# Four rearrangements of one two-layer transformer kernel: a joined pipeline, a folded query/key weight, an earlier weight rounding, and transposes by DMA

## The chip, the cores and the metric

The kernel runs on one Trainium2 chip, on all 8 of its cores. Core c works alone on sequence c of the batch (2048 tokens of width 1024); the cores exchange nothing. The metric is the device time of the slowest core in microseconds. A core has five engines, each with its own instruction queue: TensorE (PE), VectorE (DVE), ScalarE (ACT), GpSimd (POOL) and SyncE (SP), and 16 DMA engines that all queues share. In this kernel every order is written out by hand, and every wait is a semaphore wait in front of one instruction.

## The reference, cut to what is computed

```python
# layer 0, attention: gated delta rule          (x: 2048 x 1024 per core)
xn = rmsnorm(x)
q, k, v = silu(causal_conv4(xn @ q_w.T)), silu(...k_w...), silu(...v_w...)     # 16 heads, 64 / 64 / 128
S = S*exp(g_t); S += k_t outer (v_t - k_t S)*beta_t; o_t = q_t S               # scan over tokens
o = o * rsqrt(mean(o*o) + 1e-5) * o_norm_w * silu(xn @ g_w.T)                 # per head
x = layernorm(x + (o @ o_proj_w.T) @ out_proj_w.T)
# layer 0, ffn
xh = x @ Hadamard(1024);  xq = 4-bit rounding of xh, one scale per token
wq = ternary(weight), threshold 0.5 * mean|row|, times mean|row|
x = layernorm(x + xq @ wq.T)
# layer 1, attention over a window of 257 tokens
q, k, v = x @ Wq + bq, x @ Wk + bk, x @ Wv + bv
x = layernorm(x + softmax(q @ k.T / 32, |i-j| <= 128) @ v)
# layer 1, ffn: w = clip(round(w / mean|w|), -1, 1) * mean|w|; activations rounded to 8 bits, one scale per token
x = layernorm(x + bitlinear(silu(bitlinear(x, w_gate)) * bitlinear(x, w_up), w_down))   # 1024 -> 4096 -> 1024
```

## The kernel before, in words

All work goes by 16 blocks of 128 tokens (NT = 16). Stages follow each other, and between two of them every engine waits for the end of all engines of the stage ahead (`stage_over`):

- **pa** (to about 395 us): load x and the weights, RMS norm, projections to q, k and v, the causal convolution (DVE, line 476, with ACT lines 371 to 385 ahead and behind it), 32 column groups.
- **ps** (to about 1210 us): the chunked scan. POOL also casts later weights to bf16 in DRAM.
- **mb** (to about 1955 us): output projections and the Hadamard ffn as a software pipeline over blocks. `mb_tensor`, `mb_act`, `mb_vector`, `mb_sync` and `mb_pool` each hold one engine's order. Step s handles block s-1 in `OT` (transposes of o), `OP` (o_proj, line 1327) and `OU` (out_proj, line 1280), block s-2 in `X2` (transposes), `H` (Hadamard), `XQ` and `F` (ternary ffn weight, all line 1280 or 1273), and block s-4 in `X3` (transposes of the layer's result).
  Ahead of the first step stands a prologue: the ffn weight (`ffw`, 4 MB) is read twice by SP, its absolute row means are summed on PE, and it is rounded to ternary on DVE (lines 1442 to 1454).
  Between the steps run 96 pieces (128x1024 f32) of the gate, up and down weights of layer 1: POOL loads a piece into one of three buffers `wr` (line 1211), compares it with a negative threshold (line 1227), DVE compares it with the positive one and subtracts (line 1200, `signs`), POOL stores the result as fp8 (line 1215) and only then loads the next piece into a free buffer. Six pieces belong to one step.
- **pc** (to about 2146 us): queries, keys and values of layer 1 in four groups of 512 tokens (`x3t` is read back from DRAM; lines 1640 and 1650 are the matmuls), stored to DRAM.
- **at** (to the end): local attention and the BitNet ffn per block: scores, probabilities, gate and up (line 1819), 32 transposes of the hidden row h per block on PE (line 1834, `h_transposes`) with four ACT copies out of PSUM into the single buffer `hT`, and down (line 1844).

## Time and profile before

| | |
|---|---|
| device time, three runs | 3023.99, 3067.32, 3140.47 us; median 3067.32 |
| profiled execution, first to last instruction on the slowest core (7) | 3033.0 us |
| the eight cores in that execution | 2966.4 to 3033.0 us |
| busy on core 7 | PE 2342.1 us (77%), DVE 1659.8 (55%), ACT 1300.4 (43%), POOL 646.3 (21%) |
| granted TensorE clock, mean of the span | 0.83 to 0.86 over the cores |

The profile has one execution's span and states no separate device time for it; the span is 1.1% under the median of the three runs and 0.3% over the lowest. Times in the rows are microseconds unless marked ns. A chain of waits is read backwards from the last instruction: each piece is what the next one waited for, "issue" is time in which the engine waited for nothing that the profile shows. Matmul durations overlap each other, so distances between starts say more than sums of durations.

### The profile page before, as it was taken

How to read it: one execution, taken by the hardware profiler on the slowest of the kernel's cores; microseconds unless marked ns; L12 is line 12 of the kernel's file. 1: busy time of each engine (PE TensorE's matmuls, PEld its weight loads, DVE VectorE, ACT ScalarE, POOL GpSimd, SP SyncE). 2: the span in 40 equal slices, each digit the busy share in tenths (PEclk: the TensorE clock that was granted, in tenths of full speed). 3: DMA queues.
4: the chain of work that ended last, by engine and by line, in shares of the span. 5: the costliest groups of instructions: out<-in, count | busy, mean ns of one | idle time of the engine just before them, and what ended most of it. 6: DMA issues, size and time to landing. Idle time of an engine off the chain costs nothing.

```text
span 3033.0 us, 57523 instructions; the slowest of 8 cores (2966.4 to 3033.0 us)
## 1 busy us (share of the span) xinstructions
PE 2342.1 (77%) x21858; PEld 1329.9 (44%) x21858; DVE 1659.8 (55%) x2144; ACT 1300.4 (43%) x1771; POOL 646.3 (21%) x416
## 2 busy tenths in 40 slices
PE   0499768888888887236655666499689999999997
PEld 0344345555655565134433444244344444444443
DVE  0399955555656555367776677422355555544442
ACT  0677746666767676112222222111144443433332
POOL 0000023131313130177666666200000000000000
PEclk9999977767787776667787777799799999988887
DMA  9511154637464543754454444282201011001000
GB/s 177 169 74 70 70 117 113 166 103 179 115 166 128 158 112 125 226 192 156 148 160 132 140 149 147 98 294 98 93 15 42 22 42 40 24 22 35 8 14 14
DMA packets 150264, 330.21 MB, mean 109 GB/s; under 512 B 79344, under 2 KB 80752, under 8 KB 140400
## 3 DMA queue, kind: packets, MB, share of 16 engines
q1 hardware_dynamic: 114992, 153.44, 16.8%
q0 software_dynamic: 28096, 122.77, 14.7%
q10 hardware_dynamic: 6912, 50.33, 5.0%
q8 instruction: 184, 3.01, 0.4%
q14 instruction: 80, 0.66, 0.1%
HBM read 272.76 MB, written 92.60 MB: 120 GB/s over the span
## 4 chain that ended last, share of the span: by engine, by line
PE 51%; DVE 19%; issue 10%; DMA 6%; POOL 5%; ACT 4%; SPq 3%; DVEq 0%; ACTq 0%; POOLq 0%
PE banks L1819 12%; PE banks L1844 8%; DVE cv_sb L476 7%; POOL wb_sb L1227 4%; PE banks L1640 4%; PE banks L726 4%; PE banks L749 4%; PE banks L1280 3%; SPq L283 3%; PE banks L1650 2%; PE banks L842 2%; PE banks L840 2%; DMA r_sb<-ffw 2%; DMA wr_sb<-wu 1%; PE banks L735 1%
## 5 line engine op out<-in xcount | busy, mean ns | idle before, releaser
L1227 POOL TENSOR_SCALAR wb_sb<-wr_sb,thr_sb 128x1024 bf16<-128x1024 f32 x96 | 317.6, 3308 | 86.7 <-DVE thr_sb L1440 45.7
L679 POOL TENSOR_TENSOR es_sb<-e_sb,c_strict_sb 128x2048 f32<-128x2048 f32 x16 | 72.3, 4519 | 934.0 <-ACT e_sb L936 934.0
L1819 PE MATMUL banks<-tg_sb,xqT_sb 128*128 128x512 fp8e4 x1024 | 263.1, 404 | 9.3 <-ACT g_sb L1912 8.8
L1819 PE MATMUL banks<-tu_sb,xqT_sb 128*128 128x512 fp8e4 x1024 | 261.1, 401 | 0.0
L1844 PE MATMUL banks<-td_sb,hT_sb 128*128 128x512 fp8e4 x1024 | 251.9, 410 | 1.4 <-ACT hT_sb L1924 1.4
L476 DVE SCALAR_TENSOR_TENSOR cv_sb<-pre_sb,convs_sb,cv_sb 128x2048 f32<-128x2048 f32 x96 | 225.7, 2351 | 13.4 <-ACT cv_sb L378 3.6
L1759 POOL DMA_DIRECT2D y<-y_sb x16 | 8.5, 534 | 1053.1 <-DVE sm_sb L1965 927.3
L2008 DVE SCALAR_TENSOR_TENSOR h_sb<-banks,xs_sb,g_sb 128x512 bf16<-128x512 f32 x128 | 95.3, 750 | 240.4 <-ACT g_sb L1912 114.2
L1200 DVE SCALAR_TENSOR_TENSOR w_sb<-wr_sb,thr_sb,wb_sb 128x1024 fp8e4<-128x1024 f32 x96 | 147.2, 1550 | 55.4 <-POOL wb_sb L1227 54.4
L1844 PEld LDWEIGHTS banks<-td_sb,hT_sb 128*128 128x128 bf16 x1024 | 105.6, 104 | 138.2 <-issue 79.6
L1819 PEld LDWEIGHTS banks<-tu_sb,xqT_sb 128*128 128x128 bf16 x1024 | 104.7, 102 | 135.3 <-issue 61.8
L1819 PEld LDWEIGHTS banks<-tg_sb,xqT_sb 128*128 128x128 bf16 x1024 | 100.7, 103 | 124.6 <-issue 64.4
L749 PE MATMUL banks<-gw_sb,xnb_sb 128*128 128x512 bf16 x512 | 140.1, 423 | 13.1 <-DVE vb_sb L1076 10.0
L1912 ACT ACTIVATE g_sb<-banks,xs_sb 128x512 bf16<-128x512 f32 x128 | 86.8, 690 | 144.9 <-PE banks L1819 130.4
L1029 DVE TENSOR_TENSOR pl_sb<-pl_sb,banks 128x512 bf16<-128x512 bf16 x128 | 83.7, 681 | 99.6 <-PE banks L726 99.5
L1273 PE MATMUL banks<-c_ident_bf_sb,x_sb 128*128 128x128 bf16 x256 | 27.5, 273 | 120.0 <-DVE x_sb L1487 66.9
L1327 PE MATMUL banks<-oT_sb,opw_sb 128*128 128x128 bf16 x2048 | 118.8, 221 | 1.3 <-ACT oT_sb L1392 1.3
L1327 PEld LDWEIGHTS banks<-oT_sb,opw_sb 128*128 128x128 bf16 x2048 | 117.5, 99 | 5.1 <-issue 1.6
L1400 ACT ACTIVATE yq_sb<-banks,hq_sb 128x512 f32<-128x512 f32 x32 | 20.3, 685 | 225.0 <-DVE hq_sb L1530 214.0
L345 PE MATMUL banks<-xnf_sb,vw_sb 128*128 128x512 bf16 x512 | 112.6, 379 | 3.3 <-ACT pre_sb L371 3.3
L1280 PE MATMUL banks<-hpm_sb,x2f_sb 128*128 128x512 fp8e4 x256 | 84.6, 504 | 36.9 <-DVE r_sb L1496 36.9
L322 PE MATMUL banks<-c_ident_bf_sb,xk_sb 128*128 128x128 bf16 x128 | 16.2, 306 | 110.0 <-DVE xk_sb L441 110.0
(281 smaller groups left out, 4881.3 us busy)
## 6 DMA issues: line engine op xcount, KB each, us to landing
wf_sb<-wg ACTq DMA_DIRECT2D x16, 1024.0 KB, 7.2
wf_sb<-wu ACTq DMA_DIRECT2D x16, 1024.0 KB, 6.9
wf_sb<-wd ACTq DMA_DIRECT2D x16, 1024.0 KB, 5.9
wr_sb<-wg POOLq DMA_DIRECT2D x32, 512.0 KB, 4.7
wr_sb<-wu POOLq DMA_DIRECT2D x32, 512.0 KB, 4.9
wr_sb<-wd POOLq DMA_DIRECT2D x32, 512.0 KB, 4.6
xt_sb<-xtok SPq DMA_DIRECT2D x16, 512.0 KB, 4.4
s_v<-post_sb SPq DMA_DIRECT2D x16, 512.0 KB, 2.6
```

The lines of the kernel that those rows point to most:

```text
L345: mm = T_.matmul(pb[bank], qkvw_t[w][:, o:o + 128], xv[:, 4 * n:4 * n + 4, k, :], start=(k == 0), stop=(k == NCH - 1))
L476: V.scalar_tensor_tensor(cv, pre[:, i:i + T], convs_t[:, jj * 4 + i:jj * 4 + i + 1], cv, OP.mult, OP.add).then_inc(*ve.done("cv", jj))
L726: mm = T_.matmul(bank(*f)[ps_, hs(q)], lhsT, rhs, start=True, stop=True)
L749: mm = T_.matmul(bank("G", a, n), xnb_t[a % 2][:, hs(k, 128)], gw_t[:, o:o + 512], start=(k == 0), stop=(k == NCH - 1))
L1200: V.scalar_tensor_tensor(w8_t[i % 3], wr_t[i % 3], thr_t[:, w:w + 1], wb_t[i % 2], OP.is_gt, OP.subtract, saturate=False).then_inc(*VE["mb ...
L1227: G.tensor_scalar(wb_t[i % 2], wr_t[i % 3], thr_t[:, 3 + w:4 + w], None, OP.is_lt).then_inc(*wcut.done(i))
L1280: mm = T_.matmul(pb[bank], xT[:, k * 128:(k + 1) * 128], w[:, o:o + 512], start=(k == 0), stop=(k == nk - 1))
L1327: mm = T_.matmul(pb[2 + half][:, jj * 128:(jj + 1) * 128], opw_t[:, k * 1024 + j * 128:k * 1024 + j * 128 + 128], oT_t[c % 2][:, k * 128:( ...
L1640: mm = T_.matmul(pb[pc_bank(tt, 8 * w + j)], w1_t[n][:, k * 1024 + j * 128:k * 1024 + j * 128 + 128], x3[:, :, k, :], start=(k == 0), stop ...
L1819: mm = T_.matmul(pb[bank], xqT_t[c % 2][:, k * 128:(k + 1) * 128], t[:, o:o + 512], start=(k == 0), stop=(k == NCH - 1))
L1844: mm = T_.matmul(pb[4 + half], hT_t[:, k * 128:(k + 1) * 128], td_t[:, o:o + 512], start=(k == 0), stop=(k == 31))
L2008: V.scalar_tensor_tensor(h, pb[2 + n % 2], xs_t[c % 2][:, 4:5], g_t[n % 2], OP.mult, OP.mult).then_inc(*ve.done("h", c, n))
```

## The change

1. The stage pc is gone. Its value projection `V` and what is left of query and key (`T`) become a third part of the mb pipeline, for block s-3. mb now has 18 steps, and its results go to DRAM block by block.
2. Wq Wk^T is multiplied once at the start of mb (`wa`, 128 matmuls of 128x512, plus 128 matmuls two columns wide for the bias terms). The key projection is gone: `T` is x times that matrix, and the scores take x itself as keys. at has 8 matmuls two columns wide more per block, and three small DVE operations in `softmax_in`.
3. The ffn weight's means and rounding are done in pa: POOL loads each of 8 pieces twice, ACT takes absolute values with an accumulated sum in column groups 4 to 11, and rounds and signs in groups 15 to 22. The result goes to DRAM in bf16 and comes back by one transposing DMA of 1024x1024.
4. A weight piece of layer 1 is now scaled and rounded in place by DVE (line 1562) and turned into a sign by ACT (line 1489); POOL issues only the DMAs. Buffers: three `wr`, two `w8`. The reload of a buffer is issued behind the store of the piece that was in it.
5. o, x3 and h are transposed by DMAs that SP issues (128x2048, 128x1024, and 4 of 128x1024 per block); the PE transposes `OT`, `X3` and `h_transposes` and their ACT copies are gone.
6. In ps, POOL issues 16 casts instead of 24, and loads Wq and Wk transposed after the last gate matmul. The weights of layer 1's ffn are loaded for at in three lots, while the last mb steps run.

The diff, cut to its core:

```diff
 def pa_act(S):
             silu(jj)
+            if FA <= jj < FA + 8:
+                i = jj - FA
+                S.wait_ge(*ldf[i % 3](i))
+                S.activation(xk_t[0], xt_t[i % 3], AF.Abs, accum_out=fs_t[:, i:i + 1]).then_inc(*ac.done("fa", i))
+            if FQ <= jj < FQ + 8:
...
+                S.activation(xt_t[n % 3], xt_t[n % 3], AF.Identity, bias=M23,
+                             scale=fs_t[:, 16 + i:17 + i]).then_inc(*ac.done())
...
+                S.activation(xs_t0[i % 2], xt_t[n % 3], AF.Sign, bias=-M23).then_inc(*ac.done("fq", i))
 def mb_pool(G):
+        for i in range(len(W_TERN)):
+            G.wait_ge(*ac("w8", i))
+            G.dma_start(out=W_DST[W_TERN[i][0]][:, wcols(i)], in_=w8_t[i % 2]).then_inc(*stw8[i % 2].done(i))
+            if i + 3 < len(W_TERN):
+                load(i + 3)
-            G.wait_ge(*ldwr[i % 3](i))
-            G.tensor_scalar(wb_t[i % 2], wr_t[i % 3], thr_t[:, 3 + w:4 + w], None, OP.is_lt).then_inc(*wcut.done(i))
 def mb_sync(Y):
+                Y.dma_start_transpose(out=oT_t[s % 2].rearrange("p (k t) -> p k t", k=16),
+                                      in_=on_t[s % 2]).then_inc(*ld_oT[s % 2].done(s))
...
+                Y.dma_start_transpose(out=x3f_t[b % 2].rearrange("p (k t) -> p k t", k=8),
+                                      in_=x3_t[b % 2]).then_inc(*ld_x3f[b % 2].done(b))
 def mb_tensor(T_):
+        for g in range(16):
+            i, half = g // 2, g % 2
+            for k in range(NCH):
+                mm = T_.matmul(pb[g % 7], wqT_t[:, k * 1024 + i * 128:k * 1024 + i * 128 + 128],
+                               wkT_t[:, k * 1024 + half * 512:k * 1024 + half * 512 + 512],
+                               start=(k == 0), stop=(k == NCH - 1))
...
+            if 0 <= d < NT:
+                T_.wait_ge(*ld_x3f[d % 2](d))
+                for half in range(2):
+                    tok_major(4 + half, x3f_t[d % 2], wv_t, half, ("V", d, half))
+                feat_major(2, wa_t, x3f_t[d % 2], 8, 0, None)
+                feat_major(3, wa_t, x3f_t[d % 2], 8, 4, ("T", d))
 def mb_act(S):
+        def signs(s, n):
+            for i in tern_at(s, n):
+                S.wait_ge(*ve("wy", i))
+                S.activation(w8_t[i % 2], wr_t[i % 3], AF.Sign, bias=-M23, saturate=False).then_inc(*ac.done("w8", i))
 def mb_vector(V):
+        def rounds(s, n):
+            for i in tern_at(s, n):
+                w = W_TERN[i][0]
+                V.wait_ge(*ldwr[i % 3](i))
+                V.tensor_scalar(wr_t[i % 3], wr_t[i % 3], thr_t[:, w:w + 1], M23, OP.mult, OP.add).then_inc(*ve.done("wy", i))
...
+            rounds(s, 1)
+            rounds(s, 2)
 def at_sync(Y):
+                    Y.wait_ge(*ve("hq", s, g))
+                    if s and g == 0:
+                        Y.wait_ge(*pe("D", s - 1, 1))
+                    Y.dma_start_transpose(
+                        out=hT_t[:, g * 1024:(g + 1) * 1024].rearrange("p (k t) -> p k t", k=8),
+                        in_=h_t[s % 2][:, g * 1024:(g + 1) * 1024]).then_inc(*ld_hT.done(s, g))
 def at_tensor(T_):
-        def h_transposes(c, g):
...
         def down(c, half):
-            T_.wait_ge(*ac("hT", c, 3))
+            T_.wait_ge(*ld_hT(c, 3))
```

The order on PE in mb, one step before (`x_sb` with `c_ident_bf_sb` are the transposes `X2` and `X3`, `on_sb` those of o, then `H`, `OP`, `XQ`, `OU`, `F`):

```order
L1273 MATMUL banks<-c_ident_bf_sb,x_sb 128x128 x16
L1273 MATMUL banks<-c_ident_bf_sb,on_sb 128x128 x16
L1280 MATMUL banks<-hpm_sb,x2f_sb 128x512 x16
L1327 MATMUL banks<-oT_sb,opw_sb 128x128 x128
L1273 MATMUL banks<-c_ident_bf_sb,xq_sb 128x128 x8
L1280 MATMUL banks<-outw_sb,y_sb 128x512 x16
L1280 MATMUL banks<-tern_sb,xqf_sb 128x512 x16
```

The same step of the changed kernel on PE:

```order
L1382 MATMUL banks<-c_ident_bf_sb,x_sb 128x128 x8
L1390 MATMUL banks<-hpm_sb,x2f_sb 128x512 x16
L1398 MATMUL banks<-oT_sb,opw_sb 128x128 x128
L1382 MATMUL banks<-c_ident_bf_sb,xq_sb 128x128 x8
L1390 MATMUL banks<-outw_sb,y_sb 128x512 x16
L1390 MATMUL banks<-tern_sb,xqf_sb 128x512 x16
L1390 MATMUL banks<-wv_sb,x3f_sb 128x512 x16
L1398 MATMUL banks<-x3f_sb,wa_sb 128x128 x64
```

24 of the 40 transposes of a step are gone, and `V` (`wv_sb`) and `T` (`wa_sb`) stand at its end.

The order on DVE of the changed kernel, the part of a step in which the weight pieces stand (`wr_sb` are the pieces, `hq_sb` the scale of the 4-bit rounding, `r_sb` with `banks` the residual after `OU` and after `F`):

```order
L1562 TENSOR_SCALAR wr_sb<-wr_sb,thr_sb 128x1024 x2
L1609 TENSOR_REDUCE hq_sb<-banks 128x1
L1612 TENSOR_SCALAR hq_sb<-hq_sb 128x1
L1615 TENSOR_SCALAR hq_sb<-hq_sb 128x1
L1618 RECIPROCAL hq_sb<-hq_sb 128x1
L1620 TENSOR_SCALAR hq_sb<-hq_sb 128x1
L1554 TENSOR_TENSOR gl_sb<-gl_sb,ro_sb 128x2048
L1556 TENSOR_TENSOR on_sb<-on_sb,gl_sb 128x2048
L1628 TENSOR_SCALAR xq_sb<-yq_sb 128x1024
L1562 TENSOR_SCALAR wr_sb<-wr_sb,thr_sb 128x1024 x4
L1635 TENSOR_TENSOR r_sb<-r_sb,banks 128x1024
```

Before, the pieces stood in three pairs (line 1200), apart from each other; now one pair stands ahead of the 4-bit scale and four pieces in a row ahead of the first residual.

## Rows read from the trace of the kernel before

**Rows 1.** The page of the profile, its head.

```profile
span 3033.0 us, 57523 instructions; the slowest of 8 cores (2966.4 to 3033.0 us)
```

**Rows 2.** Windows, core 7: busy us (count) per engine, granted PE clock, DMA.

```profile
1210.00:1305.00 95.00, 22.28 (x36) 8.00 (x34) 42.39 (x62) 10.46 (x10) 9.54 (x10) 0.59 0.66 221
1305.00:1955.00 650.00, 399.34 (x3456) 260.97 (x3456) 450.37 (x540) 153.36 (x213) 419.50 (x282) 0.78 0.44 142
1955.00:2146.00 191.00, 167.28 (x768) 75.38 (x768) 45.97 (x64) 22.01 (x32) 9.19 (x12) 0.93 0.52 185
2146.00:2634.00 488.00, 441.75 (x2472) 218.31 (x2472) 247.16 (x404) 193.45 (x254) 4.28 (x8) 0.96 0.12 41
```

**Rows 3.** Chain of waits, 1205 to 1310 us: start, length, what.

```profile
by line: DMA r_sb<-ffw 43.5%; issue 7.4%; DVE osq_sb L1445 6.3%; DVE opw_sb L1458 6.1%; DMA wr_sb<-wg 4.8%; DVE osq_sb L1450 4.7%; ACT osq_sb L1361 4.1%; DVE yq_sb L1450 3.5%; POOL wb_sb L1227 2.7%; DMA s_o<-o_sb 2.6%; PE banks L842 2.1%; D
...
1286.35 0.71 DVE osq_sb L1452
```

**Rows 4.** Chain of waits, 1640 to 1735 us, two steps of mb.

```profile
by line: POOL wb_sb L1227 21.2%; PE banks L1280 16.2%; issue 15.6%; DMA wr_sb<-wu 8.8%; DMA wr_sb<-wd 8.4%; DVE xq_sb L1535 5.1%; PE banks L1273 3.2%; POOL s_tu L1215 3.1%; DVE w_sb L1200 2.9%; DVE hq_sb L1517 2.7%; ACT yq_sb L1400 2.3%; DV
...
1666.49 8.33 DMA wr_sb<-wu
...
1680.89 1.29 DVE hq_sb L1517 x2
...
1685.07 1.39 DVE xq_sb L1535
```

**Rows 5.** Line 1280, one form: min/median/max ns, first and last start.

```profile
L1280 PE MATMUL banks<-outw_sb,y_sb x256: 376/379/634, 1331.7 to 1921.4; 128*128 128x512 bf16 x128
```

**Rows 6.** Groups of instructions, 1305 to 1955 us: busy us, mean ns, idle before.

```profile
L1227 POOL TENSOR_SCALAR wb_sb<-wr_sb,thr_sb 128x1024 bf16<-128x1024 f32 x94 | 311.9, 3318 | 41.1 <-DMA wr_sb<-wu 17.1 <-DMA wr_sb<-wd 10.0 <-DMA wr_sb<-wg 6.7
...
L1477 DVE TENSOR_TENSOR gl_sb<-gl_sb,rstd_sb 128x2048 bf16<-128x2048 bf16 x16 | 36.5, 2284 | 0.0
...
L1480 DVE TENSOR_TENSOR on_sb<-on_sb,gl_sb 128x2048 bf16<-128x2048 bf16 x16 | 30.9, 1934 | 1.7
...
L1499 DVE TENSOR_TENSOR r_sb<-r_sb,x_sb 128x1024 f32<-128x1024 f32 x16 | 20.1, 1257 | 1.7
...
L1379 ACT ACTIVATE x2f_sb<-banks 128x1024 bf16<-128x1024 bf16 x16 | 16.4, 1024 | 37.5 <-PE banks L1273 37.5
```

**Rows 7.** Timeline of PE, 1686 to 1723 us: start, length, what.

```profile
1686.71 1.01 PE L1273 MATMUL banks<-c_ident_bf_sb,xq_sb 128*128 128x128 bf16 x8 [5.07 <-DVE xq_sb L1535]
...
1692.55 3.62 PE L1280 MATMUL banks<-tern_sb,xqf_sb 128*128 128x512 fp8e4 x16
...
1715.08 7.31 PE L1327 MATMUL banks<-oT_sb,opw_sb 128*128 128x128 bf16 x128
```

**Rows 8.** Chain of waits, 1950 to 2180 us.

```profile
1957.02 20.78 DMA x3t_sb<-s_x3f
...
2131.51 13.83 PE banks L1650 x64
```

**Rows 9.** DMA issues: queue, count, KB each, median us to landing.

```profile
wr_sb<-wu POOLq DMA_DIRECT2D x32, 512.0 KB, 4.9
...
qr_sb<-s_q SPq DMA_DIRECT2D x16, 256.0 KB, 9.2
...
s_x<-x_sb SPq DMA_DIRECT2D x16, 256.0 KB, 2.2
```

**Rows 10.** Timeline of PE, 2410 to 2512 us, one block of at.

```profile
2431.33 0.61 PE L1834 MATMUL banks<-c_ident_bf_sb,h_sb 128*128 128x128 bf16 x8
...
2455.19 7.07 PE L1844 MATMUL banks<-td_sb,hT_sb 128*128 128x512 fp8e4 x32
...
2496.29 7.07 PE L1844 MATMUL banks<-td_sb,hT_sb 128*128 128x512 fp8e4 x32
...
2503.64 7.07 PE L1844 MATMUL banks<-td_sb,hT_sb 128*128 128x512 fp8e4 x32
```

**Rows 11.** Timeline of ACT, 225 to 250 us, the convolution.

```profile
230.46 1.91 ACT L385 ACTIVATE post_sb<-cv_sb 128x2048 bf16<-128x2048 f32 x1 [1.47 <-DVE cv_sb L476]
```

More of the change, by code:

```diff
@@ L257, in program @@
     w_gate = sig("w_gate_loaded", 16)
+    ldf = [sig(f"ffw_loaded{i}", 16) for i in range(3)]
+    st_fq = [sig(f"ffw_stored{i}", 16) for i in range(2)]
+    st_fsc = sig("fsc_stored", 16)
+    FA, FQ = 4, 15
     def chan(jj):
@@ L620, in pa_over @@
         E.wait_ge(*stg.end())
+        for i in range(2):
+            E.wait_ge(*st_fq[i].end())
+        E.wait_ge(*st_fsc.end())
     def ps_sync(Y):
@@ new lines, in program @@
+    wa_t = high("wa", 8192)
+    wv_t = high("wv", 8192)
+    fsc_t = high("fsc", 1024, F32)
+    bvb_t = high("bvb", 1024, F32)
+    on_t = high.pair("on", 2048)
+    gl_t = high.pair("gl", 2048)
+    osq_t = high("osq", 1024, F32)
+    oT_t = high.pair("oT", 2048)
+    y0_t = high.pair("y0", 1024)
+    r2_t = high.pair("r2", 1024, F32)
+    x2_t = high.pair("x2", 1024)
+    wr_t = [high(f"wr{i}", 1024, F32) for i in range(3)]
+    st_t = high.pair("bnst", 12, F32)
+    mv2_t = high("mv2", 2, F32)
@@ L1261, in mb_tensor @@
         scan_over(T_)
[L1262 to L1271 removed]
+        T_.matmul(pb[7][:, 0:48], ones32, wsum_t, start=True, stop=True).then_inc(*pe.done("wsum"))
@@ new lines, in mb_tensor @@
+        T_.wait_ge(*ve("winv"))
+        T_.wait_ge(*ve("b2"))
+        for v, w in ((0, wkT_t), (1, wqT_t)):
+            for j in range(8):
+                for k in range(8):
+                    T_.matmul(pb[7][:, 64 + 16 * v + 2 * j:66 + 16 * v + 2 * j],
+                              w[:, k * 1024 + j * 128:k * 1024 + j * 128 + 128],
+                              b2_t[:, (8 * v + k) * 2:(8 * v + k) * 2 + 2], start=(k == 0), stop=(k == 7))
+        T_.matmul(pb[7][:, 96:97], ones32, bp_t[:, 8:9], start=True, stop=True).then_inc(*pe.done("uc"))
@@ L1272, in transposes, with tok_major @@
+        T_.wait_ge(*ve("wa", 14))
+        T_.wait_ge(*ac("wa", 15))
+        def transposes(bank, src, key):
             for k in range(8):
-                mm = T_.transpose(pbb[bank][:, k * 128:(k + 1) * 128],
-                                  src[:, (n0 + k) * 128:(n0 + k + 1) * 128], idb)
+                mm = T_.transpose(pbb[bank][:, k * 128:(k + 1) * 128], src[:, k * 128:(k + 1) * 128], idb)
             mm.then_inc(*pe.done(*key))
-        def tok_major(bank, xT, nk, w, cols, half, key):
-            for k in range(nk):
-                o = k * cols + half * 512
+        def tok_major(bank, xT, w, half, key, split=None):
+            for k in range(NCH):
+                if split and k == NCH // 2:
+                    T_.wait_ge(*split)
+                o = k * 1024 + half * 512
@@ new lines, in program @@
+    scan_es.close()
+    main = Shelf(R0, TOP)
+    tg_t = main("tg", 8 * 4096, F8)
+    tu_t = main("tu", 8 * 4096, F8)
+    td_t = main("td", 32 * 1024, F8)
+    h_t = main.pair("h", 4096)
+    kr_t = [main(f"kr{i}", 1024) for i in range(4)]
+    vr_t = [main(f"vr{i}", 1024) for i in range(4)]
+    qb_t = main.pair("qb", 1024)
+    x3c_t = main.pair("x3c", 1024)
+    x4_t = [main(f"x4{i}", 1024, F32) for i in range(3)]
+    hT_t = main("hT", 4096)
+    y4_t = main("y4", 1024, F32)
+    xq4_t = main("xq4", 1024)
@@ L1556, in program @@
+    y_t = side.pair("y", 1024, F32)
+    xqT_t = side.pair("xqT", 1024)
     wat = {"g": [sig(f"tg_loaded{n}", 16) for n in range(4)],
@@ L1734, in at_sync @@
         pe, ve = PE["at"], VE["at"]
[L1735 to L1753 removed]
+        Y.wait_ge(*PE["mb"]("OP", NT - 1, 1))
@@ L1757, in at_pool @@
+        G.wait_ge(*PE["mb"]("F", NT - 1, 1))
+        for n in range(4):
+            weights("u", tu_t, s_tu, n)
+        G.wait_ge(*PE["mb"]("T", NT - 1))
+        G.dma_start(out=td_t, in_=s_td).then_inc(*wat["d"][0].done())
         for c in range(NT):
@@ L1779, in scores @@
                                    start=(k == 0), stop=(k == NCH - 1))
+            for k in range(NCH):
+                mm = T_.matmul(pb[6][:, 384:386], kr_t[a % 4][:, k * 128:(k + 1) * 128],
+                               c_t[:, 2 * k:2 * k + 2], start=(k == 0), stop=(k == NCH - 1))
             mm.then_inc(*pe.done("SC", a))
```

992 lines of the change are left out of this document (451 added, 541 removed).

## The prediction

> **What bounds the kernel now.** I read the windows by stage first, then the chains of waits inside the stages that the change touches, then single instructions for prices. The reader should see three things in the windows [rows 2]. In 1305 to 1955 us PE is busy 399.34 of 650 us and DVE 450.37, so neither fills the stage. In 1955 to 2146 us PE is busy 167.28 of 191: that stage is matmul and little else. In 2146 to 2634 us PE is busy 441.75 of 488: the last stage is bound by PE, and what does not shorten PE's own work there gives little.
>
> The chain through two steps of mb [rows 4] names what holds the 650 us: POOL's comparison (line 1227) is 21.2% of it, the loads of weight pieces 17.2% in two rows, "issue" 15.6%, PE's line 1280 only 16.2%. So the weight ring sets the pace: a compare of 3318 ns on average [rows 6] is followed by a store, a load of up to 8.33 us [rows 4], and the next compare, while DVE's order waits behind it. The output projection's 16 blocks start from 1331.7 to 1921.4 us [rows 5]; subtracting one block's 16 matmuls of 3.62 us in all [rows 7], a step takes (1921.4 - 3.4 - 1331.7)/15 = 39.1 us. Ahead of the steps, the chain from 1205 to 1310 us is 43.5% ffn weight loads [rows 3], with the reciprocal, the rounding passes and the scaling behind them. pc begins with a 20.78 us wait for x3 read back [rows 8].
>
> **What the change costs and saves.** The sum is made against the span of 3033.0 us [rows 1].
>
> *mb and pc.* From the end of the scan at 1210 to 2146 us stand 936 us in three windows [rows 2]. In their place comes a prologue, and 18 steps of which 14 hold all three blocks.
>
> PE's work in a full step: two groups of 8 transposes at 1.01, three products of 16 matmuls (`H`, `OU`, `F`) at 3.62, `OP` at 7.31 [rows 7]; `V` at a quarter of 13.83 = 3.46 [rows 8]; `T` at half of `OP` = 3.65. Sum 27.3 us. DVE did 450.37/16 = 28 us a step [rows 2], and now a piece costs it one pass of 0.71 [rows 3] instead of a comparison in two operands; I take under 28. Neither sets the step, so the loop does. I follow it from the second residual's normalised x2 round to the next one: `X2` 1.01, its copy 1.02, `H` 3.62; from the maximum to the rounding of xq 4.18 as now (1680.89 to 1685.07 [rows 4]), and about 3 more because both gate products (2.28 and 1.93 [rows 6]) now stand between them and only some 1.2 of that lies beside ACT; xq 1.39. Then the four weight passes in a row on DVE. The last of them needs the buffer that the first of this group left: pass 0.71, sign on ACT 1.02 (as the copy of the same size [rows 6]), reload 4.9 [rows 9] to 8.33, pass 0.71. Behind that stand six passes over 128x1024 (`OU` residual, statistics, `F` residual, the sum with x2, statistics, x2) at 1.26 [rows 6] = 7.6; `OU` and `F` on PE are covered by the reload. Sum 29.2 to 32.6 us. The present chain holds 15.6% of issue that no such list contains, so divided by 0.844: 34.6 to 38.7 us. I take 36 us, nearer the median landing than the longest one. Queued behind this wait on DVE are both residuals, so PE's `X2` waits for it; `V` and `T` (7.1 us) run inside it.
>
> Prologue: 128 matmuls of A at 3.62 per 16 are 29 us, 128 narrow ones at most an `OP`, 7.3; with waits 45. Steps 1 and 2 hold one and two blocks: `OP`, `OU`, four passes and a reload are 22, and I put 30 for the second; 14 x 36 = 504; the last two, without `OP` and `OU` and then `V` and `T` alone, 40; the six pieces ahead of step 1, with three reloads, 15. That is 656; with 38.7 per step 694. I take 675, because SP carries more stores and loads per step than now. The ffn prologue is not in it, since its loads and passes are gone from here, and x3 is never read back in one lot. So 936 becomes 678 with 3 us of stage change: **-258 us**. At the upper end of the loop it is -239, at PE's 27.3 plus 3 for waits (next bound, if the reload is quicker) 14 x 6 = 84 more, -340.
>
> *pa.* In each column group ACT idles 1.47 us behind DVE [rows 11]. An absolute value with its sum is about 1.2 us: covered. Rounding and sign are two passes of 1.02 plus their waits, 2.35, of which 0.9 is not covered: 8 groups, **+7 us** (0 if the DVE stays late, 13 if the load is late too). If that cover were gone, all 16 extra passes would be worth about 28 us.
>
> *ps.* Eight casts fewer, and two loads of 2 MB after the last gate product, in a stage that ends on PE: 0.
>
> *at.* Gone are four groups of 8 transposes of at most 0.61 [rows 10], 2.4 us of PE per block, and the four copies of 1.02 that share ACT with the gates. Added are 8 narrow matmuls (8/128 of 7.31, 0.5) and three small DVE operations, at most 1.2 us (five such ones and a rounding on ACT lie in the 4.18 us above, behind a maximum of 1.29), in front of the exponential; the gates stand behind that on ACT and the gate products behind the gates, so part of the 2.4 comes back as a later gate. Bounds: 16 x 1.9 = -30, and +10 if the gate is what is late at every block. I take **-10**.
>
> *Transposes by DMA.* Nothing here transposes in a DMA. From below: 256 KB stored as whole rows lands in 2.2 us; from above, for the shapes that exist: 256 KB read in short runs takes 9.2 [rows 9]. I take 5, nearer the first, as SBUF rows are read whole. In at the room is known: `D` of one block ends at 2455.19 + 7.07 = 2462.3 and the next starts at 2496.29 [rows 10], 34.0 us for four transposes, 8.5 each if they run one after another. Under that they cost nothing and the cover is the gate and up products. In mb, o and x3 have half a step each. Cost **0**; at 9.2 it is (4 x 9.2 - 34.0) x 16 = +45.
>
> Sum: 3033.0 - 258 + 7 - 10 = 2772 us in the span of such an execution. The median of the runs is 1.1% above the profiled span, which gives 2803: **predicted 2800 us**, 8.7% under the median of now.
>
> **The rivals.**
>
> *Slow transposes (other side).* If a transpose of 128x1024 takes t and four do not overlap, a block of at is 4t plus the two `D` (48.45 between starts, 2503.64 against 2455.19 [rows 10], less 34.0 = 14.4). Every us above 8.5 costs 64 us. The 268 us gained in mb, pc and at, less pa's 7, are gone at t = 12.6, and it is slower by over 2% at 13.6. For it: elements of 2 bytes are shorter runs than those of the 9.2 us row. Against it: each is issued as soon as its quarter of h is rounded, so they may overlap. At t = 18 (twice 9.2) it is 2800 + 9.5 x 64 = about 3400.
>
> The Trainium skill, "VectorE: DVE Perf Modes", section "The three transpose paths", gives 1309 ns for a 128x128 transpose by DMA against 390 ns on TensorE, and its rule prefers TensorE where PSUM will do. An estimate from it is 8 x 1.309 = 10.5 us for 128x1024 if the eight run in series, and (10.5 - 8.5) x 64 = +128 us, a time of about 2930. "Advanced Engine Details and Errata", section "X-Bar Transpose (TRN2)", calls them as fast as regular DMAs, by which they are hidden here; no run here shows either.
>
> *The ring still holds a step at 40 us.* The reload now waits for store and sign, and four pieces stand together: the wait moved from POOL's compare to DVE. If two reloads per step are late instead of one, a step gains 5 us and the early steps likewise: 2800 + 14 x 4 to 14 x 8 = 2856 to 2912, about 2880. For it: loads of 8 us stand in the present chain. Against it: the compare of 3.3 us, once per piece, is gone from the ring.
>
> *The reload is hidden.* Without POOL's traffic in SBUF, gate products and landings are short, and PE's 27.3 plus 3 us sets the step: 2800 - 14 x 5.7 = 2720. Whether PE then keeps the upper clock matters more than now; the stage ran at 0.78 granted [rows 2], and the prices above were read there.
>
> *The transfers or the fold do not run as written*, such as a transpose split into thousands of small pieces that fill all DMA queues. That is the slow end of the first rival, and counted there.
>
> **How the numbers follow.** Forecast 0.60, ring at 40 us 0.15, reload hidden 0.11, slow transposes 0.14. Of the last, a part (0.05) lies between 8.5 and 12 us, 2810 to 3000, where it is still faster or about equal; 0.09 is slower by over 2%. A measurement of this kernel can tell about 2% from no change. So faster: 0.60 + 0.15 + 0.11 less 0.03 for sums of small misses, plus 0.02 of the transposes = 0.85; same 0.06; slower 0.09. The range reaches from the hidden reload, 2690 with the lower of the runs, to the ring at 40 us with transposes near 9 us, 2930. Outside it are 0.07 below and about 0.13 above.
>
> **What would show it.** Right: `H` of successive blocks starts 34 to 39 us apart; in the chain of mb the load of `wr` still stands, once per step, with no POOL comparison; V and T end inside the step and no stage pc follows; the at blocks keep about 48 us at the upper clock, and no PE wait names `hT`. Wrong: transposes that land after 8.5 us and PE waits before line 1844's successor; steps of 40 us or more with DVE idle for `wr`; ACT as the engine that sets the column groups in pa over all 32 of them; a prologue of mb beyond 60 us. The prediction fails first on the loop of mb, since two thirds of the gain comes from it, and it was summed from prices of instructions that stand in another order.

## The result, and the profile after

The changed kernel takes **2736.57 us** (median of four runs, 2735.15 to 2741.09). The kernel before took 3045.65 us in the runs beside it (median of four, 2989.98 to 3140.47), and the ratio is **0.912 [0.9071, 0.917]**. Executions in which the cores of one die ran at a lower granted clock than the other's are left out of the ratios and of the times of the experiments, but not of the 3045.65, so the ratio is not that of the two medians.

The head of the page, engines, and shares of the path that ended last:

```profile
span 2734.2 us, 57027 instructions; the slowest of 8 cores (2700.8 to 2734.2 us)
...
PE 2152.4 (79%) x21828; PEld 1251.7 (46%) x21828; DVE 1508.1 (55%) x2039; ACT 1298.3 (47%) x1797; POOL 333.1 (12%) x337
...
PE 41%; DVE 24%; issue 12%; ACT 9%; DMA 8%; another core or an unknown queue 3%; POOL 1%; DVEq 1%; SPq 0%; ACTq 0%; POOLq 0%
```

Where the time went is read from the starts of marker lines on every core: the first and last convolution of pa, the last `o_sb` (the scan's end), the first `OP`, the first and last `H`, the first gate product of at and its last down product. Medians over the 8 cores, us:

| stretch | before | after | change |
|---|---|---|---|
| convolutions, first to last | 234.3 | 240.1 | +5.8 |
| to the scan's end | 826.8 | 825.6 | -1.2 |
| scan's end to first `OP` | 111.2 | 61.8 | |
| scan's end to first `H` | 140.5 | 107.2 | -33 |
| one step of mb, `H` to `H` | 38.6 | 34.9 | 15 x -3.7 = -55 |
| last `H` to first gate product | 245.4 | 83.2 | -162 |
| sum: scan's end to first gate product | 968.9 | 719.8 | -249 |
| first gate product to last down product | 788.4 | 776.8 | -12 |

A step here is the time between first and last `H` start, less one block's 3.6 us, over 15, as in [rows 5]. The `H` matmuls (those on `hpm_sb`) of the changed kernel, core 2: count, ns min/median/max, first and last start:

```profile
L1390 PE MATMUL banks<-hpm_sb,x2f_sb x256: 376/586/634, 1335.5 to 1863.8; 128*128 128x512 fp8e4 x128
```

(1863.8 - 3.6 - 1335.5)/15 = 35.0 us. The chain of waits of this kernel from 1655 to 1727 us, two steps (start, length, what), answers [rows 4]:

```profile
by line: DMA wr_sb<-wd 18.9%; issue 15.6%; PE banks L1390 8.2%; DVE gl_sb L1554 6.4%; DVE wr_sb L1562 4.7%; DVE bnst_sb L1250 3.9%; DVE r_sb L1639 3.6%; DVE r_sb L1642 3.4%; DVE vo_sb L1544 3.4%; DVE vs_sb L1661 3.4%; DVE r_sb L1635 3.4%; D
...
1664.14 2.30 DVE gl_sb L1554
...
1667.68 0.69 DVE xq_sb L1628
...
1671.43 6.56 DMA wr_sb<-wd
...
1678.75 1.23 DVE r_sb L1635
```

POOL's comparison, 21.2% in [rows 4], is gone. A reload of `wr` is left, once per step, and behind it stands the first residual (L1635): the first of the four passes in a row ends, ACT takes the sign, the reload of that buffer is issued at 1671.43, and the fourth pass waits for it. In the timeline of the same step DVE's idle time and PE's are two ends of one wait (start, length, engine, line, then idle before it and its releaser):

```profile
1677.85 3.62 PE L1390 MATMUL banks<-wv_sb,x3f_sb 128*128 128x512 bf16 x16
1678.08 0.75 DVE L1562 TENSOR_SCALAR wr_sb<-wr_sb,thr_sb 128x1024 f32<-128x1024 f32 x1 [6.76 <-DMA wr_sb<-wd]
1681.30 3.74 PE L1398 MATMUL banks<-x3f_sb,wa_sb 128*128 128x128 bf16 x64
1685.86 0.81 DVE L1648 TENSOR_SCALAR x_sb<-r_sb,mv_sb,rs_sb 128x1024 bf16<-128x1024 f32 x1
1687.51 1.22 DVE L1661 TENSOR_TENSOR vs_sb<-banks,bvb_sb 128x1024 bf16<-128x1024 f32 x1
1688.87 1.01 PE L1382 MATMUL banks<-c_ident_bf_sb,x_sb 128*128 128x128 bf16 x8 [3.83 <-DVE vs_sb L1661]
```

DVE waits 6.76 us for the piece; PE runs `V` and `T` meanwhile and then waits 3.83 us for DVE. That last wait has a part that belongs to the join: x2 is ready when L1648 ends, at 1686.67, but `X2` writes a bank of PSUM that `V` has filled, and starts 2.20 us later, behind x3 and behind `V`'s copy (`vs`, L1661).

The granted clock of the stage, first to last `H` on core 2, is 0.90. `H` itself still runs at the lower level of 1.2 GHz for most of its time: from 1656.0 to 1660.4 us, just behind PE's waits for DVE and ACT, the granted clock was 0.50, and in the second step of this chain the 16 matmuls take 5.33 us.

**The base.** The stages shrank by 256 us in the medians; the slowest span shrank by 3033.0 - 2734.2 = 298.8. Most of the difference is the core that the sum was made against. Windows of core 7 of the kernel before (busy us and count per engine, granted clock, DMA share, GB/s), its last 399 us:

```profile
2634.00:3033.00 399.00, 381.43 (x1748) 173.23 (x1746) 168.02 (x269) 138.03 (x176) 4.26 (x8) 0.80 0.05 18
```

and the last 400 us of core 2 of the changed one:

```profile
2334.00:2734.00 400.00, 364.85 (x1863) 169.33 (x1860) 203.81 (x343) 128.71 (x174) 5.33 (x10) 0.99 0.17 47
```

Before, cores 6 and 7 took 838.2 and 844.3 us for at, 50 and 56 above the median of 788.4, at a granted clock of 0.80 to 0.81 in a stretch where the other six cores had 0.98 to 1.0. Cores 4 and 5 lost 30 us elsewhere, in the convolutions (264.4 and 265.7 us). The slowest core with neither took 3000.3 us, and from there the span fell by 266. After, all eight take 776.2 to 777.4 for at. No run here shows why those cores fell behind; in the first experiment below cores 4 and 5 are late in at (795.1 and 792.4 us against 776), so such a loss is not peculiar to the kernel before.

### The profile page after: what moved, and what is told of

It reads as the page before. It is cut to its first block, busy times and chain, and to the rows that moved or that the text cites. A ratio compares the mean times of both kernels' runs of the same rounds, so it can differ in the third digit from the quotient of the medians.

```text
span 2734.2 us, 57027 instructions; the slowest of 8 cores (2700.8 to 2734.2 us)
## 1 busy us (share of the span) xinstructions
PE 2152.4 (79%) x21828; PEld 1251.7 (46%) x21828; DVE 1508.1 (55%) x2039; ACT 1298.3 (47%) x1797; POOL 333.1 (12%) x337
## 4 chain that ended last, share of the span: by engine, by line
PE 41%; DVE 24%; issue 12%; ACT 9%; DMA 8%; another core or an unknown queue 3%; POOL 1%; DVEq 1%; SPq 0%; ACTq 0%; POOLq 0%
PE banks L1861 8%; PE banks L1848 8%; DVE cv_sb L520 6%; PE banks L804 4%; PE banks L781 3%; PE banks L1390 3%; PE banks L897 2%; PE banks L895 2%; DMA wr_sb<-wd 1%; DMA wr_sb<-wu 1%; DMA wr_sb<-wg 1%; PE banks L790 1%; PE banks L793 1%; POOL es_sb L730 1%
## 5 line engine op out<-in xcount | busy, mean ns | idle before, releaser
L1848 PE MATMUL banks<-tg_sb,xqT_sb 128*128 128x512 fp8e4 x1024 | 243.4, 381 | 27.3 <-ACT g_sb L1927 27.3
L1848 PE MATMUL banks<-tu_sb,xqT_sb 128*128 128x512 fp8e4 x1024 | 241.9, 379 | 0.0
L1861 PE MATMUL banks<-td_sb,hT_sb 128*128 128x512 fp8e4 x1024 | 228.1, 382 | 7.5 <-DMA hT_sb<-h_sb 7.5
L1489 ACT ACTIVATE w_sb<-wr_sb 128x1024 fp8e4<-128x1024 f32 x96 | 98.3, 1052 | 151.9 <-DVE wr_sb L1562 96.1
L1562 DVE TENSOR_SCALAR wr_sb<-wr_sb,thr_sb 128x1024 f32<-128x1024 f32 x96 | 69.7, 754 | 129.8 <-DMA wr_sb<-wd 45.7
L1941 ACT ACTIVATE hy_sb<-h_sb,xs_sb 128x1024 f32<-128x1024 bf16 x64 | 68.3, 1137 | 72.2 <-DVE hm_sb L2038 63.2
L1390 PE MATMUL banks<-outw_sb,y_sb 128*128 128x512 bf16 x256 | 63.0, 391 | 48.2 <-ACT y_sb L1521 31.9
```

What stands on the lines that cost most here:

```text
L1390: mm = T_.matmul(pb[bank], xT[:, k * 128:(k + 1) * 128], w[:, o:o + 512], start=(k == 0), stop=(k == NCH - 1))
L1489: S.activation(w8_t[i % 2], wr_t[i % 3], AF.Sign, bias=-M23, saturate=False).then_inc(*ac.done("w8", i))
L1848: mm = T_.matmul(pb[bank], xqT_t[c % 2][:, k * 128:(k + 1) * 128], t[:, o:o + 512], start=(k == 0), stop=(k == NCH - 1))
L1861: mm = T_.matmul(pb[4 + half], hT_t[:, k * 128:(k + 1) * 128], td_t[:, o:o + 512], start=(k == 0), stop=(k == 31))
```

## The experiments

Short diffs are against the changed kernel unless another is named. `rounds(s, n)` is DVE's in-place rounding of the n-th pair of weight pieces of step s, `signs(s, n)` ACT's pass behind it, `gated(s)` the two gate products on `on_sb`. The theory of the prediction was that the reload, at its place in DVE's order, sets the step; its rivals were PE's own work (`V`, `T`) and the ring's transfers themselves.

### The step of mb

**DVE's order by one cut.** The gate products and the third pair of pieces both move.

```diff
 mb_act:  -signs(s, 2) behind xqf     +signs(s, 2) behind rs2
 mb_vector:
-            if s < NT: gated(s)        # ahead of xq
             xq; rounds(s, 1)
-            rounds(s, 2)
+            if s < NT: gated(s)
             OU residual, statistics
+            rounds(s, 2)
```

> The changed kernel with two moves in mb's order on DVE: the gate products of the next block stand behind the rounding of xq and the first two of the four weight passes instead of ahead of them, and the last two weight passes stand behind the statistics of the OU residual (their signs on ACT behind the rstd). My theory: the step of 35.4 us holds a wait of some 6.8 us for the reload of wr and 2 to 3.5 us of gate products in its loop; with both covered PE's 28 us plus 2 is next, so H starts about 30 us apart and the time falls by 14 x 5 = 70 us to about 2665. Rival: the reload was only the last of several equal waits (PE's own work, signs on ACT), the step stays at 34 us or more and the time within 20 us of 2736.

2697.4 us, 0.8973 [0.8916, 0.9031]. The step fell to 31.8 us (31.4 to 32.1), and scan's end to first gate product to 670.4. The reload has a longer cover, yet it is still a fifth of the chain from 1620 to 1690 us:

```profile
by line: PE banks L1390 25.1%; DMA wr_sb<-wd 20.2%; issue 12.2%; DVE vo_sb L1544 7.0%; DVE wr_sb L1562 6.5%; ACT osq_sb L1473 6.1%; PE banks L1398 5.1%; ACT w_sb L1489 4.7%; DVE vs_sb L1661 3.5%; POOL s_td L1291 1.9%; PE banks L1382 1.8%; D
```

So the order costs about 3 us a step. The step did not reach 30.

**PE's share taken away.** `V` and `T` keep one of their eight slices of the contraction; seven eighths of both products are left out.

```diff
-                    tok_major(4 + half, x3f_t[d % 2], wv_t, half, ("V", d, half))
+                    tok_major(4 + half, x3f_t[d % 2], wv_t, half, ("V", d, half), nk=1)
-                feat_major(2, wa_t, x3f_t[d % 2], 8, 0, None)
+                feat_major(2, wa_t, x3f_t[d % 2], 1, 0, None)
```

> The changed kernel with V and T cut to the first of their eight slices (the other seven are left out): 6.2 us of PE work less per step. My theory, that the loop through the reload of wr sets the step and V and T run inside it: the step stays within 1 us of 35.4, the time falls by at most 20 us, 6 of them in the last step, which has V and T alone. Rival, that PE's work sets the step: 14 x 6.2 = 87 us less, 2650.

2738.8 us, 0.9132 [0.9049, 0.9216]. The `H` line, core 2:

```profile
L1390 PE MATMUL banks<-hpm_sb,x2f_sb x256: 379/631/631, 1306.2 to 1837.6; 128*128 128x512 fp8e4 x128
```

The step is 35.2 on this core, 35.1 in the median: the 3.62 + 3.74 us of matmul per step were hidden. Only the last steps, which have nothing else, are 5 us shorter (78.1 from the last `H`). One side effect stands against this reading, and it is small: with PE busy 340 us between first and last `H` instead of 420, the granted clock there is 0.82 instead of 0.90 on core 2, the median `H` matmul takes 631 ns instead of 586, and a block of `H` about 0.3 us longer. So the matmuls moved out of pc cost next to nothing inside a full step. The run leaves DVE's copies of `V` and `T` in place, and with them the 2.20 us by which `X2` starts late; what that wait costs no run here shows.

**The two moves apart.** First `gated(s)` alone behind xq, ahead of rounds 1 and 2:

```diff
-            if s < NT: gated(s)        # ahead of xq
             xq
+            if s < NT: gated(s)
             rounds(s, 1); rounds(s, 2)
```

> The changed kernel with the first of the two moves alone: both gate products stand behind the rounding of xq on DVE, ahead of the four weight passes. The rounding comes 2.3 us earlier, the first of the four passes 1.2 us later (3.5 us of products behind a wait of 1.2 for ACT). If the loop runs through the reload of wr, as I read the chain, the step does not get shorter: 35 to 36.3 us against 34.9. Rival: the products delay xq and with it PE, and that sets the step: 32.5 to 33.5 us.

2751.2 us (one run), step 35.9: a microsecond worse, as expected. Second the third pair alone:

```diff
 mb_act:    -signs(s, 2) behind xqf             +signs(s, 2) behind rs2
 mb_vector: -rounds(s, 2) behind rounds(s, 1)   +rounds(s, 2) behind the OU residual's statistics
```

> The changed kernel with the second move alone: the last two of the four weight passes stand behind the residual and the statistics of OU. If the reload of wr is in the loop, 3 us of DVE work now run beside its 6.8 us and the step falls by about 3 us, to 31.5 to 32.5 us, as with both moves together. Rival: it takes both moves, this one alone gives under 1 us.

2698.9 us (one run), step 32.3, scan's end to first gate product 680.5 (39 less). Its chain from 1600 to 1700 us:

```profile
by line: PE banks L1390 31.4%; PE banks L1398 14.3%; issue 9.0%; ACT w_sb L1489 6.9%; DVE vo_sb L1544 4.9%; DVE wr_sb L1562 4.3%; ACT osq_sb L1473 4.2%; DMA wr_sb<-wd 4.0%; DMA wr_sb<-wu 3.9%; DVE vs_sb L1661 3.7%; ACT x2f_sb L1504 2.1%; DV
```

The reload falls from 18.9% to 7.9% of the chain and PE's lines make 46%. DVE's weight passes on core 2, in the changed kernel and in this run (busy, mean ns, then idle before them and its releasers):

```profile
L1562 DVE TENSOR_SCALAR wr_sb<-wr_sb,thr_sb 128x1024 f32<-128x1024 f32 x96 | 69.7, 754 | 129.8 <-DMA wr_sb<-wd 45.7 <-DMA wr_sb<-wg 43.8 <-DMA wr_sb<-wu 40.1
L1562 DVE TENSOR_SCALAR wr_sb<-wr_sb,thr_sb 128x1024 f32<-128x1024 f32 x96 | 68.7, 747 | 20.5 <-DMA wr_sb<-wg 16.2 <-DMA wr_sb<-wu 3.2 <-issue 0.5
```

DVE waited 129.8 us for pieces in all, and 20.5 with the pair moved. The cause of the 34.9 us is that four weight passes stand in a row: the first residual waits for a buffer that was emptied a moment before. Not all of the 2.6 us is the wait itself: with it the granted clock of the stage rose from 0.90 to 0.95 on core 2, and a block of `H` became some 0.7 us shorter. The gate products ahead of xq are not a cause by themselves: moved alone they gained nothing; on top of the third pair they are worth 0.5 us a step (32.3 to 31.8).

**The rounding alone, on the kernel before.** Its three pairs stay where they stood; DVE rounds, ACT takes the sign, POOL only issues DMAs. No join, no fold, no transposing DMA.

```diff
-            V.scalar_tensor_tensor(w8_t[i % 3], wr_t[i % 3], thr_t[:, w:w + 1], wb_t[i % 2], OP.is_gt, OP.subtract, ...)
+            V.tensor_scalar(wr_t[i % 3], wr_t[i % 3], thr_t[:, w:w + 1], M23, OP.mult, OP.add)
+            S.activation(w8_t[i % 3], wr_t[i % 3], AF.Sign, bias=-M23, ...)
-            G.tensor_scalar(wb_t[i % 2], wr_t[i % 3], thr_t[:, 3 + w:4 + w], None, OP.is_lt)
```

> The kernel before the change with one part of it alone: a weight piece is scaled and rounded by DVE and signed by ACT, POOL issues only DMAs. H of successive blocks starts 38.6 us apart before (37.7 to 39.5 over the cores) and 34.9 us after the whole change. My theory: POOL's compare of 3.3 us per piece was what made the ring slow, so this part alone brings the step to 33 to 35 us, and the join of V and T costs nothing on top. Rival: the step fell because transposes left PE and ACT, this part alone stays at 37 us or more.

2877.8 us (one run). Its `H` line, core 2, and the chain from 1500 to 1565 us:

```profile
L1276 PE MATMUL banks<-hpm_sb,x2f_sb x256: 376/380/634, 1347.8 to 1820.6; 128*128 128x512 fp8e4 x128
...
by line: PE banks L1276 27.6%; PE banks L1323 22.0%; DMA wr_sb<-wu 17.0%; issue 8.1%; PE banks L1269 5.1%; DVE gl_sb L1476 3.4%; ACT w_sb L1206 3.3%; ACT y_sb L1408 2.4%; DVE wr_sb L1198 2.4%; DVE r_sb L1495 2.3%; DVE r_sb L1542 2.1%; DVE b
```

The step falls from 38.6 to **31.3** us, lower than in the changed kernel and below what I expected, and PE is most of the chain. Scan's end to first gate product is 852.6: 116 of the 249 us come from this one part. The rest of the change brings the other 133: first `H` 25 earlier (132.0 to 107.2), the end of mb 164 shorter (247.1 to 83.2), and 15 x 3.6 = 54 given back. The order of the pieces is the likely reason for these 54, as the joined kernel with its pairs apart, below, is back at 31.0.

Part of the gain is not the ring. Without POOL's comparison beside them some of DVE's own passes became shorter, as the second gate product shows, core 2, before and in this run (min/median/max):

```profile
L1480 DVE TENSOR_TENSOR on_sb<-on_sb,gl_sb x16: 1870/1952/1954, 1304.7 to 1885.0; 128x2048 bf16<-128x2048 bf16 x16
L1479 DVE TENSOR_TENSOR on_sb<-on_sb,gl_sb x16: 1224/1225/1226, 1319.4 to 1787.5; 128x2048 bf16<-128x2048 bf16 x16
```

The rounding to xq, which `XQ` waits for, fell likewise, from a mean of 1294 ns to 694. So some of the 7.3 us per step, 0.6 us at least, can come from there.

### The last stage

**Without the bias term.** The eight matmuls two columns wide and three DVE operations go. What they add is one number per query row, the same for all keys, and a softmax over keys doesn't see it. The factor 1/32 moves into the operation that adds the mask.

```diff
-            for k in range(NCH):
-                mm = T_.matmul(pb[6][:, 384:386], kr_t[a % 4][...], c_t[:, 2 * k:2 * k + 2], ...)
-            V.tensor_reduce(sm_t[:, 3:4], pb[6][:, 384:386], AX.X, OP.add)
-            V.tensor_tensor(sm_t[:, 3:4], sm_t[:, 3:4], bb_t, OP.add)
...
```

> The changed kernel without the per-query bias term of the scores (a constant over a query's keys, which softmax does not see): 8 narrow matmuls and three small DVE operations less per block of at. My theory: these stand in the chain from scores through the exponential to the gates, which took back most of what the transposes freed; a block gets 0.5 to 0.9 us shorter, the time 8 to 14 us. Rival: they are hidden beside the gate products, 0 to 3 us.

2724.6 us (two runs), 0.9069 [0.8989, 0.9149]. First gate product to last down product is 765.1 instead of 776.8 (764.5 to 766.7 over the cores).

**Transposes of h back on PE.**

```diff
-                    Y.dma_start_transpose(out=hT_t[...], in_=h_t[s % 2][...])
+        def h_transposes(c, g): ...           # 8 PE transposes into a bank
+                    S.activation(hT_t[:, g * 1024:(g + 1) * 1024], pbb[6 + g % 2], AF.Copy)
```

> The changed kernel with the transposes of h back on PE and their copies back on ACT, as before the change; all else is kept. From the first gate product to the last down product the changed kernel takes 776.8 us on every core. My theory: the DMA transposes cost nothing and took PE and ACT work out of the loop of a block, so this stretch gets 15 to 25 us longer, to about 798. Rival: the gate chain sets the block in either form, 776 to 782 us; second rival, that the DMA transposes cost something: shorter than 776.

2765.7 us (one run); that stretch is 798.0 us. So the 12 us of at are two larger terms: -21 by the transposing DMAs (798.0 to 776.8), and +10 to +12 by the bias term (788.4 before to 798.0 with PE's transposes, 765.1 to 776.8 with the DMAs). The changed kernel's costliest groups have the down products' idle time (busy, mean ns, then idle before and releaser), and its DMA issues the landings (count, KB, median us):

```profile
L1861 PE MATMUL banks<-td_sb,hT_sb 128*128 128x512 fp8e4 x1024 | 228.1, 382 | 7.5 <-DMA hT_sb<-h_sb 7.5
```

```profile
hT_sb<-h_sb SPq DMA_TRANSPOSE x64, 2.8
...
fsc_sb<-s_fsc SPq DMA_DIRECT2D x1, 512.0 KB, 30.9
...
oT_sb<-on_sb SPq DMA_TRANSPOSE x16, 4.7
x3f_sb<-x_sb SPq DMA_TRANSPOSE x16, 4.2
```

PE waits 7.5 us for hT in the whole stage, and a transpose of 128x1024 lands in 2.8 us, where 8.5 were free. The Trainium skill, "VectorE: DVE Perf Modes", section "The three transpose paths", has 1309 ns per 128x128: eight in series would be an estimated 10.5 us, and the trace disagrees with that estimate. The Trainium skill, section "Rules for kernel authors" of that page, prefers TensorE where PSUM will do; going by it here cost 21 us of at (798.0 against 776.8). The Trainium skill, "Advanced Engine Details and Errata", section "X-Bar Transpose (TRN2)", calls transposing DMAs as fast as ordinary ones; against the 2.2 us of a 256 KB store [rows 9] the 2.8 us come near it.

### The prologue and the end of mb

In the timeline of the changed kernel from 1260 to 1325 us:

```profile
1266.18 18.30 PE L1364 MATMUL banks<-wkT_sb,wqT_sb 128*128 128x512 bf16 x72 [24.96 <-DVE wa_sb L1586]
1268.52 17.67 SPq L1339 DMA_TRANSPOSE tern_sb<-s_fq  x1
...
1313.50 1.86 PE L1390 MATMUL banks<-outw_sb,y_sb 128*128 128x512 bf16 x4 [16.34 <-ACT y_sb L1517]
```

PE stands 24.96 us in the middle of the fold: DVE's copies of its first half stand behind a wait for the biases and the scale `fsc`, a load that took 30.9 us while POOL's weights were arriving. Then it stands 16.34 us for y0, which ACT copies behind the signs of six pieces.

**The small loads on a signal of their own.**

```diff
+    ld_late = sig("late_loaded", 16)
-        ... bvb_t ... .then_inc(*ld_small.done())      # fsc_t likewise
+        ... bvb_t ... .then_inc(*ld_late.done())
+                if b == 0: V.wait_ge(*ld_late.end())   # ahead of the first F residual
```

> The changed kernel, but DVE no longer waits in the prologue of mb for the scale fsc and the bias of V with the small biases; it waits for them ahead of their first use. My theory: the 31 us load of fsc behind POOL's 4 MB load held the copies of A and with them PE; the first OP comes about 20 us earlier than now (65 us after the scan's end) and the time falls by 15 to 20 us. Rival: the load of opw (20 us) and its scaling hold the first OP as long, gain under 6 us.

2741.9 us, 0.9121 [0.9058, 0.9183]; first `OP` at 55.5 instead of 61.8, first `H` at 107.9. That theory fell: 6 us came, not 20, and none of it reached the first `H`. Its chain from 1215 to 1345 us has other waits of the same kind in that place:

```profile
1226.03 22.52 DMA bqk_sb<-bk
...
1264.84 31.01 SPq L1340
```

A 4 KB load takes 22.52 us to land, and the one transpose of 1024x1024 now holds SP's queue for 31.01 us.

**Both ends.** The bias loads go ahead of the rows and are waited for apart from `fsc`, and the 1024x1024 transpose goes behind the next rows; at's first loads are issued ahead of the last block's x3 transpose, and POOL's second lot of ffn weights waits for that transpose.

```diff
 mb_sync: bqk loads ahead of load_row(0); tern transpose behind load_row(1)
+            if b == NT - 1: ... load kr, vr (2 each), qb, x3c of at      # ahead of the x3 transpose
 at_pool:
+        G.wait_ge(*ld_x3f[(NT - 1) % 2](NT - 1))
```

> The changed kernel with its two ends rearranged. Prologue: the small biases are loaded first and waited for apart from fsc, and the 1024x1024 transposing DMA of the ffn weight is issued behind the loads of block 1 on SP instead of ahead of them. End of mb: the first loads of at are issued ahead of the last block's transpose, and the up weights are loaded only once that transpose has landed. My theory: the first H comes 18 to 28 us earlier (it starts about 110 us after the end of the scan), because SP was held 31 us by the large transpose; and the first gate product 12 to 22 us earlier (83 us after the last H). Together 30 to 50 us. Rival: the loads that POOL issues (11 MB) hold both ends, each gains under 6 us.

2723.3 us (one run). The end is what I expected: 63.1 instead of 83.2 from the last `H`. What it shortened are these two waits of the changed kernel, from 1895 to 1946 us:

```profile
1898.12 5.99 PE L1390 MATMUL banks<-wv_sb,x3f_sb 128*128 128x512 bf16 x16 [14.17 <-DMA x3f_sb<-x_sb]
...
1925.70 1.86 PE L1802 MATMUL banks<-kr_sb,qb_sb 128*128 128x128 bf16 x16 [18.02 <-DMA qb_sb<-s_q]
```

Of their 32 us 20 came out, as a wait of 13.27 us for the first probabilities stands there now. The prologue did not move (first `H` 110.4): in its chain from 1215 to 1345 us stand the store and the reload of pieces:

```profile
1281.91 13.78 DMA s_tg<-w_sb
...
1297.91 14.86 DMA wr_sb<-wg
```

**The pieces one step later.** None is left ahead of step 1.

```diff
-        i = 3 * s + n
+        i = 3 * (s - 1) + n
-        signs(0, 0); signs(0, 1); signs(0, 2)      # rounds(0, n) likewise
```

> The changed kernel with one edit: the six weight pieces that stand ahead of mb's first step go with step 1, and every later piece one step later. The earlier theory on the prologue (SP held by the large transpose) fell: rearranging SP's order left the first H where it was. Theory now: the first copy y0 on ACT, and with it OU of block 0, stands behind the signs of those six pieces, whose reloads and stores take 6 to 14 us each while 11 MB of other loads are in flight. So the first H comes 20 to 30 us earlier (82 instead of 107 us after the scan's end) and the first gate product 15 to 25 us earlier (700 instead of 720 us after the scan's end), as the last step now holds pieces. Rival: the load of outw or of block 1 holds the start, under 8 us.

2729.3 us (one run); first `H` at 94.3, 13 earlier, half of what I expected, and 6.6 of it left at the gate. The wait for y0 in the timeline from 1280 to 1330 us is the one that shrank:

```profile
1295.58 1.49 PE L1390 MATMUL banks<-outw_sb,y_sb 128*128 128x512 bf16 x3 [5.49 <-ACT y_sb L1514]
```

So the six pieces ahead of step 1 cost 13 us of the prologue. What the late loads beside POOL's weights cost stays open: the two runs ahead of this one did not move the first `H`, and the last run below, in which POOL's first weights wait for SP's first row, reaches 84.9 with other moves beside that one.

### Put together

The ends, no bias term, and DVE's order (ACT's to match) with the pairs of pieces apart (against the run of both ends):

```diff
-            gated(s); xq; rounds(s, 1); rounds(s, 2); r2; ln2; u3; r3; ln3; x2; x3
+            xq; gated(s); rounds(s, 1); r2; ln2; u3; r3; ln3; x2; rounds(s, 2); x3
```

> All that helped or is expected to, together: the ends as in the run with both ends rearranged, no per-query bias term (a constant over the keys, which softmax does not see), and in mb's steps the gate products behind xq, the second pair of weight passes behind them, the third pair behind x2, with ACT's copies of y0 and xqf ahead of the signs. My theory: with no reload in the loop PE's 28 us and two us of waits set the step, 30 us; 2736 less 15 x 4.9, less 40, less 11 gives about 2610 us. Rival: the chain through ACT (squares, head sums, maximum) holds the step at 32 us as in the first reordering, 2640 or more.

2657.06 us, **0.88 [0.8743, 0.8856]**; step 31.0, first `H` 109.1, last `H` to gate 65.6, at 765.6. That is 47 us over the 2610 expected: the step gave 15 x 3.9 = 58 instead of 74, and the prologue, which was to bring about half of the 40 put down for the ends, did not move. Nor did the reload leave the loop: in the chain from 1560 to 1630 us two rows of it make 28.1%, so what holds the step at 31 is open. With the pieces a step later, `opw` waiting for the first row, the output weights ahead of the pieces, and a piece's reload issued ahead of the store of its signs:

```diff
-        i = 3 * s + n
+        i = 3 * (s - 1) + n
+        G.wait_ge(*ldg[0](0))                      # ahead of opw's load
+        G.dma_start(out=outw_t, in_=s_wout)        # now ahead of the first pieces
```

> The run with everything together, plus the shift of the weight pieces by one step, POOL's first large load behind the loads of block 0, and a piece's reload issued ahead of the store of its signs. Theory: 20 to 30 us from the shift, 8 to 12 from the earlier gate products of block 0 (the copies of A wait for them), little from the reload; 2657 less 35 is about 2620. Rival: the steps at the end of mb take back what the start gains, 2645 or more.

2628.4 us, **0.8747 [0.8711, 0.8782]**, the fastest: first `H` at 84.9, step 31.1, scan's end to first gate product 621.4. Against the changed kernel's 719.8 that is 98 us, of which the step gives about 57, the prologue 22 and the end 15.

## Why the prediction came out as it did

**The mechanism of mb held.** The step was followed through one reload behind four passes, 36 us; it measures 34.9 with that reload in the chain once per step, 6.56 and 7.05 us long where 4.9 to 8.33 was allowed. That the total came so near is in part luck, since errors inside the loop offset each other. From the maximum to xq the prediction put 4.18 + 3 + 1.39 = 8.6 us, and it took 6.5 (1661.85 to 1668.37): xq and a gate product are shorter without POOL's comparison beside them, which only a rival had said. `H` was put at 3.62 us and took 5.33 at the lower clock, and the list ends at x2 where `X2` waits 2.20 us more, for x3 and `V`'s copy. The rivals of 40 us and of 30 us did not come, but the two-move and the third-pair runs show what separates them: where the pair stands. The prediction listed the pieces' place as given and did not ask what the order of before would do with the same rounding, which is 31.3.

**The parts of the 249 were mis-sized, and offset each other.** The prediction counts from 1210 us, the scan's end on its core, to 2146, the end of pc, which is some 31 us short of the first gate product; 719.8 less that is about 689, against its 678. The first `H` was put at 45 + 15 + 22 and a few, about 85; it came at 107.2, because the prologue was priced as matmul work plus waits of a few us; 13 of these 22 us are the six pieces in front of y0, and for the rest no run isolates the cause. Its own sign of being wrong, a prologue beyond 60 us, came by a little: 61.8 to the first `OP`. The end behind the last `H` was put at some 34 and was 83.2 - 31 = 52: the last transpose and at's first load were taken at their usual landings, and PE waited 14.17 and 18.02 us for them. The step gave back 15 x 1.1 = 16. The 19 us added "because SP carries more" covered most of that; as a reason it was too vague, though loads that SP issues were among the late ones.

**pa: +7 predicted, +5.8 measured** between the first and last convolution, and where it was put: on core 2 ACT's passes behind the convolution start 7.37 us apart from group to group, before as after, also in the groups that take absolute values; in those that round they start up to 8.03 us apart, 0.65 more, where 0.9 was forecast. **ps: 0 and -1.2.**

**at: -10 predicted, -12 measured, from the wrong sizes.** The transposes on PE were worth 21 us and the bias term costs 10 to 12. The second was bounded at +10 and then set off within the first; neither was priced alone. The landing of a transpose, taken as 5 us with 8.5 free, was 2.8, though a PE wait does name `hT`, 7.5 us in all, where none was expected.

**The step that failed is the base.** The sum was made on core 7, whose second half of at ran at a granted clock of 0.80. Its page listed eight spans from 2966.4 to 3033.0, and the excess of 56 us in at was there to be read; it does not belong to the kernel. It stayed in the sum, and so most of the 2772 - 2734 = 38 us by which the span came out lower. The scaling by 1.1% to a median of three runs adds 28 us where the changed kernel's median lies 2 above its span. The two make the 63 us between 2800 and 2737. The ratio, in which they nearly cancel, was 2800/3067 = 0.913; that it meets 0.912 so closely is luck, as parts of the sum were off by up to 22 us in both directions.
